# A decoder layer: new orders for the first and the last group of heads and for the attention's drain

## The diff under test

In the drain, the rests of the output projection's weights are made by GpSimd in quarters at steps 26 to 29 of the attention, in place of one piece after it; two output projections stand between the last score and value products, in other PSUM banks (0 and 1); the loops over tiles are written out, and the residual's bias is added two tiles ahead. In the first group, VectorE makes the rests of the output weights and of the values, the turning of a head's scores comes after another half of the next head's queries, and the second group's first queries and the first group's first turned probabilities come before the loop. In the last group, the value products of the group before and of its own stand up to half a group sooner, with their high parts and rests, and GpSimd's rests stand in another order. The diff, cut; ScalarE's lists change in the same way.

```diff
                     qk_split(*qk_split_at(i))
                 if 2 <= i < NI // 2 + 2:
                     clear_shift(i - 2)
+                if i in WO_TURNS:
+                    k = i - WO_TURNS[0]
+                    pool.wait_ge(wo_hi, 1)
+                    minus(wos[:, 0, k], wos[:, 1, k], woraw[:, k]).then_inc(wo_lo, 1)
 
             def wq_low(h, j):
                 pool.wait_ge(wq_hi, h + 1)
                 minus(wqs[:, j, 0], wqs[:, j, 1], wqraw[:, j]).then_inc(wq_lo, 1)
 
 
-            pool.wait_ge(wo_hi, 1)
-            minus(wos[:, 0], wos[:, 1], woraw[:]).then_inc(wo_lo, 1)
+            def biased_residual(t):
+                pool.wait_ge(d_xres[t % 2], 16 * (t // 2) + 16)
+                nc.gpsimd.tensor_tensor(xres[:, t % 2], xres[:, t % 2], outbs[:], ALU.add).then_inc(o_res, 1)
+
+            def rstd1(t):
+                s = t % 2
+                pool.wait_ge(o_ve, t + 1)
+                nc.gpsimd.tensor_tensor(small[:, 64 + s:65 + s], small[:, 62 + s:63 + s], mhalf[:, 0:1],
+                                        ALU.pow).then_inc(o_rstd, 1)
+
+            pool.wait_ge(d_bias, 16)
+            biased_residual(0)
+            biased_residual(1)
             wq_low(0, 0)
             wq_low(1, 1)
-            pool.wait_ge(d_bias, 16)
-            with pool.Fori(0, NT // 2) as u:
-                for s in range(2):
-                    pool.wait_ge(d_xres[s], 16 * u + 16)
-                    nc.gpsimd.tensor_tensor(xres[:, s], xres[:, s], outbs[:], ALU.add).then_inc(o_res, 1)
-                    pool.wait_ge(o_ve, 2 * u + s + 1)
-                    nc.gpsimd.tensor_tensor(small[:, 64 + s:65 + s], small[:, 62 + s:63 + s], mhalf[:, 0:1],
-                                            ALU.pow).then_inc(o_rstd, 1)
+            for t in range(NT):
+                rstd1(t)
+                if t + 2 < NT:
+                    biased_residual(t + 2)
+                if t in (3, 4):
+                    wq_low(t - 1, t - 1)
 
 
             def prob_of(j):
...
-                query_rms(h + 2)
-                add_mask(h + 2, 2)
                 wx_low(h, 0)
-                less_max(h + 2, 2)
                 pool.wait_ge(z_hi, g + 1)
                 minus(vsp[:, 0], vsp[:, 1], VTx[:, g]).then_inc(z_lo, 1)
                 wx_low(h + 1, 1)
+                query_rms(h + 2)
+                add_mask(h + 2, 2)
+                wx_low(h + 2, 2)
+                less_max(h + 2, 2)
+                wx_low(h + 3, 3)
                 over_sum(h + 2, 2)
                 query_rms(h + 3)
-                wx_low(h + 2, 2)
+                base_low(0)
                 add_mask(h + 3, 3)
-                wx_low(h + 3, 3)
+                base_low(1)
                 less_max(h + 3, 3)
-                base_low(0)
+                base_low(2)
                 over_sum(h + 3, 3)
-                for k in range(1, KC):
-                    base_low(k)
-
-            wq_low(2, 2)
-            wq_low(3, 3)
-            attend(0)
-            with pool.Fori(1, XG - 1) as g:
+                base_low(3)
+
+            def first_attend():
+
+                wq_low(4, 0)
+                for j in range(3):
+                    query_rms(j)
+                    add_mask(j, j)
+                    less_max(j, j)
+                    if j < 2:
+                        wq_low(5 + j, 1 + j)
+                    over_sum(j, j)
+                query_rms(3)
+                add_mask(3, 3)
+                less_max(3, 3)
+                over_sum(3, 3)
+                wq_low(7, 3)
+
+            first_attend()
+            attend(1)
+            with pool.Fori(2, XG - 1) as g:
                 finish(g - 1)
                 attend(g)
...
+            a_low(0)
             ot_out(NI - 2)
+            a_low(1)
+            dve.wait_ge(wo_lo, KC)
+            wq_high(0, 0)
+            wq_high(0, 1)
+            layer1a(0)
             norm_out(NI - 2)
+            layer1b(0)
+            layer1a(1)
+            a_low(2)
             ot_out(NI - 1)
-            a_low(0, 0)
+            a_low(3)
             norm_out(NI - 1)
-            a_low(1, 1)
-            layer1a(0, 0)
-            with dve.Fori(1, NT // 2) as u:
-                for s in range(2):
-                    t = 2 * u + s
-                    a_low(t, s)
-                    layer1b(t - 2, s)
-                    layer1a(t - 1, 1 - s)
-                    x1_low(t - 2, s)
-            layer1b(NT - 2, 0)
-            layer1a(NT - 1, 1)
-            x1_low(NT - 2, 0)
-            layer1b(NT - 1, 1)
-            x1_low(NT - 1, 1)
+            layer1b(1)
+            for t in range(2, NT):
+                layer1a(t)
+                if t == 2:
+                    a_low(t + 2)
+                x1_low(t - 2)
+                if 2 < t < NT - 2:
+                    a_low(t + 2)
+                if t in (3, 4):
+                    wq_high(0, t - 1)
+                layer1b(t)
+            x1_low(NT - 2)
+            x1_low(NT - 1)
...
+            def first_wx_low(j):
+                dve.wait_ge(wx_hi, j + 1)
+                tt(wxs[:, j, 1], wxraw[:, j], wxs[:, j, 0].bitcast(F32), ALU.subtract).then_inc(wx_lo, 1)
+
+            def first_z_low():
+                dve.wait_ge(z_hi, 1)
+                tt(vsp[:, 1], VTx[:, 0], vsp[:, 0].bitcast(F32), ALU.subtract).then_inc(z_lo, 1)
+
+            def first_group():
+
+                next_wq(0, 0)
+                mean_square(0, 0)
+                scores_out(0, 0)
+                row_max(0, 0)
+                next_wq(0, 1)
+                first_wx_low(0)
+                row_sum(0, 0)
+                first_wx_low(1)
+                mean_square(0, 1)
+                scores_out(0, 1)
+                row_max(0, 1)
+                next_wq(0, 2)
+                first_wx_low(2)
+                row_sum(0, 1)
+                first_wx_low(3)
+                mean_square(0, 2)
+                scores_out(0, 2)
+                first_z_low()
+                row_max(0, 2)
+                next_wq(0, 3)
+                row_sum(0, 2)
+                mean_square(0, 3)
+                scores_out(0, 3)
+                row_max(0, 3)
...
                 vw_low(f, 3)
                 xt_low(f, 3)
                 row_sum(g, 0)
+                vw_low(f, 4)
+                y_sum(f, 0, 0)
                 mean_square(g, 1)
-                y_sum(f, 0, 0)
+                vw_low(f, 5)
                 scores_out(g, 1)
                 y_sum(f, 0, 1)
+                vw_low(f, 6)
                 row_max(g, 1)
-                vw_low(f, 4)
-                vw_low(f, 5)
+                y_sum(f, 1, 0)
+                vw_low(f, 7)
                 row_sum(g, 1)
-                y_sum(f, 1, 0)
+                y_sum(f, 1, 1)
+                y_sum(f, 2, 0)
                 mean_square(g, 2)
-                vw_low(f, 6)
-                vw_low(f, 7)
                 scores_out(g, 2)
                 row_max(g, 2)
-                y_sum(f, 1, 1)
+                vw_low(g, 0)
+                y_sum(f, 2, 1)
                 row_sum(g, 2)
-                y_sum(f, 2, 0)
+                vw_low(g, 1)
+                y_sum(f, 3, 0)
                 mean_square(g, 3)
                 scores_out(g, 3)
-                y_sum(f, 2, 1)
-                vw_low(g, 0)
+                vw_low(g, 2)
                 row_max(g, 3)
-                vw_low(g, 1)
-                y_sum(f, 3, 0)
-                vw_low(g, 2)
-                row_sum(g, 3)
                 y_sum(f, 3, 1)
                 vw_low(g, 3)
-                for k in range(4):
-                    xt_low(g, k, k % 2)
-                    vw_low(g, 4 + k)
-
-            wq_high(0, 2)
-            wq_high(0, 3)
+                vw_low(g, 4)
+                row_sum(g, 3)
+                xt_low(g, 0, 0)
+                vw_low(g, 5)
+                xt_low(g, 1, 1)
+                vw_low(g, 6)
+                vw_low(g, 7)
+                xt_low(g, 2, 0)
+                xt_low(g, 3, 1)
+
             dve.wait_ge(y_init, NT + 2)
...
+            turn_max(NI - 1)
+            turned(NI - 2, 0)
+            values(NI - 3)
+            turn_att(0)
+            turned(NI - 2, 1)
+            turn_out(NI - 3)
+            turn_att(1)
+            turned(NI - 1, 0)
+            values(NI - 2)
+            pe.wait_ge(wo_lo, KC)
+            out_product(0)
+            turned(NI - 1, 1)
+            turn_out(NI - 2)
+            out_product(1)
+            turn_att(2)
             values(NI - 1)
+            turn_att(3)
 
             def queries(g, j, nh):
 
                         lambda b, k: x1T[:, b, k, nh * 512:(nh + 1) * 512]).then_inc(q_mm, 1)
 
 
-            pe.wait_ge(wo_lo, 1)
-            pe.wait_ge(s_exp, 4 * NI)
-            out_product(0, 0)
+            out_product(2)
             turn_out(NI - 1)
-            with pe.Fori(1, NT // 2) as u:
-                turn_att(2 * u, 0)
-                out_product(2 * u - 1, 1)
-                turn_x1(2 * u - 2, 0)
```

(334 more changed lines are left out.)

189 lines of the change are left out of this document (29 added, 160 removed).

## What the kernel has to compute

```python
x = _layernorm(x + attn(x))     # 32 heads of 16, rope, causal, softmax, out_w, out_b
x = _layernorm(x + xattn(x))    # 32 query heads of 128, 8 key/value heads
x = _layernorm(x + ffn(x))      # base_w plus the two best of 8 experts of rank 16

def xattn(hidden):
    q = rmsnorm(heads(hidden @ q_proj_w.T), q_norm_w)
    k = rmsnorm(repeat(heads(ctx @ k_proj_w.T), 4), k_norm_w)
    v = repeat(heads(ctx @ v_proj_w.T), 4)
    attn = softmax(q @ k.T / sqrt(128) + mask)
    return merge(attn @ v) @ o_proj_w.T
```

## Where the time went without the edit

| | |
|---|---|
| time, median of 3 runs | 785.07 us (783.05 to 787.83) |
| the profiled execution | 787.79 us, span 786.0 us |
| mean granted TensorE clock | 0.975 |
| TensorE busy | 740.2 us (94%) |
| VectorE busy | 508.4 us (65%) |
| ScalarE busy | 396.1 us (50%) |
| GpSimd busy | 371.0 us (47%) |

### Its profile

How to read it: one execution, slowest core, us unless ns; L and a number is a source line. 1 busy time by engine, 2 the same in 40 slices (tenths; PEclk the granted TensorE clock), 3 DMA queues, 4 the chain that set the end, 5 groups by cost and what they waited for, 6 DMA issues and landing times.

```text
span 786.0 us, 12822 instructions
## 1 busy us (share of the span) xinstructions
PE 740.2 (94%) x4504; PEld 534.2 (68%) x4504; DVE 508.4 (65%) x845; ACT 396.1 (50%) x751; POOL 371.0 (47%) x347
## 2 busy tenths in 40 slices
PE   5899999999999788979999999999999999988995
PEld 4788875555555466657777777777777777766873
DVE  4887776877777287236656666566666574668846
ACT  2251126777777534446645576455564665664210
POOL 3632012342100434585574755846657557373708
PEclk9999997999999899999999999999999999997998
DMA  8505990091930013111120110111101002000002
GB/s 326 181 6 101 165 183 2 3 149 23 153 119 32 1 53 95 53 55 41 28 80 13 40 53 27 60 33 40 53 26 53 13 17 90 1 0 1 1 1 107
DMA packets 23154, 48.74 MB, mean 62 GB/s; under 512 B 4622, under 2 KB 5390, under 8 KB 22414
## 3 DMA queue, kind: packets, MB, share of 16 engines
q1 hardware_dynamic: 23114, 48.20, 24.8%
HBM read 33.02 MB, written 2.10 MB: 45 GB/s over the span
## 4 chain that ended last, share of the span: by engine, by line
PE 77%; POOL 9%; DVE 6%; issue 5%; ACT 2%; DMA 1%; POOLq 0%; SPq 0%; DVEq 0%
PE ps L1481 30%; PE ps L1758 11%; PE ps L1485 7%; PE ps L1747 6%; PE ps L1628 4%; PE ps L1705 4%; PE ps L1612 4%; PE ps L1582 3%; PE ps L1615 3%; PE ps L1585 2%; PE ps L1699 2%; POOL fout L616 2%; POOL xres L484 1%; PE ps L1895 1%; POOL small L495 1%
## 5 line engine op out<-in xcount | busy, mean ns | idle before, releaser
L1481 PE MATMUL ps<-x1T,wqs 128*128 128x512 f32 x768 | 191.2, 399 | 1.4 <-DVE x1T L1159 1.4
L1481 PEld LDWEIGHTS ps<-x1T,wqs 128*128 128x128 f32 x768 | 141.8, 190 | 29.7 <-DVE x1T L1159 1.7
L1101 DVE TENSOR_REDUCE small<-ps 128x4 f32<-128x1024 f32 x64 | 78.0, 1223 | 16.5 <-PE ps L1585 15.1
L665 ACT ACTIVATE pt<-ps 128x512 f32<-128x512 f32 x128 | 69.5, 595 | 32.9 <-PE ps L1615 32.1
L764 ACT ACTIVATE sq<-ps 128x512 f32<-128x512 f32 x64 | 38.2, 596 | 94.9 <-PE ps L1481 94.3
L1481 PE MATMUL ps<-ws,xs 128*128 128x512 f32 x288 | 68.8, 398 | 0.8 <-ACT KTx L638 0.8
L495 POOL TENSOR_TENSOR small<-small,mhalf 128x8 f32<-128x8 f32 x32 | 52.5, 1642 | 24.5 <-DVE small L1201 24.5
L1481 PEld LDWEIGHTS ps<-ws,xs 128*128 128x128 f32 x288 | 54.7, 192 | 12.3 <-ACT KTx L638 1.0
L438 POOL COPY vst<-vx 128x128 f32<-128x128 f32 x32 | 9.3, 293 | 111.7 <-PE ps L1628 108.3
L501 POOL TENSOR_TENSOR prob<-prob,maskx 128x512 f32<-128x512 f32 x32 | 41.2, 1286 | 37.8 <-DVE prob L1207 37.8
L1747 PE MATMUL ps<-wxs,vsp 128*128 128x512 f32 x192 | 54.5, 417 | 4.3 <-DVE vwa L1233 4.2
(11 more groups left out here) (178 smaller groups left out, 1448.0 us busy)
## 6 DMA issues: line engine op xcount, KB each, us to landing
stk<-cpt SPq DMA_DIRECT2D x96, 128.0 KB, 6.1
wqraw<-in_wqT SPq DMA_DIRECT2D x32, 256.0 KB, 2.6
wxraw<-in_woT SPq DMA_DIRECT2D x32, 256.0 KB, 2.6
wraw<-in_wqkv SPq DMA_DIRECT2D x3, 1024.0 KB, 11.9
kvraw<-in_wkT SPq DMA_DIRECT2D x2, 1024.0 KB, 6.6
kvraw<-in_wvT SPq DMA_DIRECT2D x2, 1024.0 KB, 10.7
xraw<-in_xT SPq DMA_DIRECT2D x8, 256.0 KB, 6.0
xres<-in_x SPq DMA_DIRECT2D x8, 256.0 KB, 2.7
```

The costliest lines, as they stand in the source:

```text
L665: nc.scalar.activation(pt[:, i % 2, u // 2, u % 2, :, :], heads(ps[:, 4 + u % 2, :], 2), ACT.Exp, scale=0.25).then_inc(s_exp, 1)
L1101: nc.vector.tensor_reduce(heads(top_of(i, c), 2), ps[:, 2 * c:2 * c + 2, :].rearrange("p r (j k) -> p r j k", j=2), AX.X, ALU.max).then_in ...
L1481: last = mm(dst, left(a, k), right(b, k), start=at_ == 0, stop=at_ == len(n) - 1)
```

## Forecast, written ahead of the run

The prediction took TensorE to bound the kernel, with idle time and the slow clock after it to win. 785.1 us less 4.5 (drain) and 5.5 (last group), with zero for the first group, gave 775 us, range 766 to 784.

## Measured

Change in run time: -0.49%.

The changed kernel takes 781.68 us (median of 20 runs, 778.59 to 784.63) against 786.11 us before (20 runs, 781.76 to 788.97): a ratio of 0.9951, with a 95% interval of 0.9934 to 0.9968. The gain of 4.4 us is less than half of the 10 us that was forecast, though the time lies in the range that was given; as a share it is 0.49%, just inside the outcome "within 0.5%", which had a chance of 0.17. Executions of one kernel differ by up to 7 us, and the faster ones have the higher mean granted clock (0.984 to 0.985 in the changed kernel's three fastest, 0.973 in its two slowest), so the parts of the change are compared by stretches of single traces and, where times are given, by ratios with their 95% intervals. The profiled execution has a span of 781.1 us (786.0 before).

A forecast was written before the change was run, and what follows sets the result against it.

The forecast's parts named there:

- The drain: In the attention's drain, TensorE's idle time and slow clock make 5.7 us, of which 4.5 us were counted as gain.
- sum zero: First group: GpSimd's chain gets 2.8 us shorter, but the first head's chain starts 2.9 us later, so no net gain.
- The last group: From 700 to 720 us: 6.1 us TensorE idle and 2.8 us slow clock; 5.5 of 8.9 us counted as gain.
- The way to a slower kernel that the prediction named: First group: the query half ahead of the turning delays every head, 11.5 us; others return 3 us each, giving 790 us.

## Review

### Why the prediction was right in its direction and wrong in its size

The main cause of the measured outcome: the drain's new order gains 8.7 us (53.93 to 45.23), and the last group's new order, which was to gain 5.5 us, costs 2.15 (62.10 to 64.25); the first group's costs about 1 us more. With the new drain alone, both groups as before, the kernel took 777.34 us, ratio 0.9907; with all three parts it took 781.68, ratio 0.9951. That this lies in the range of 766 to 784 us is partly luck: the drain was counted 4.2 us too low, which made up for more than half of the 7.7 us that were missed in the last group.

**The drain: right in the mechanism, counted at half its size.** The prediction took 4.5 us from idle time and slow clock of three windows of 4 us. The idle time was spread over the whole drain: TensorE idled for 9.48 of 53.93 us before (53.93 less 44.45) and for 4.29 of 45.23 after. The other 3.5 us are busy time that shrank (44.45 to 40.94) for the same products, with the granted clock at 0.94 before and 1.00 after: the first projection's twelve matmuls took 4.92 us before, where the windows grant 0.56 to 0.59, and 3.00 after. The term should have been worked out over the stretch, not from its worst windows. How the 8.7 us divide between the earlier weight rests, the projections between the last score products, the other banks and the residual isn't shown; no run takes these apart.

**The first group: "sum zero" was wrong by about 1 us.** The prediction set a GpSimd chain that is 2.8 us shorter against scores that are turned 2.9 us later. The later start was right: the first mean square came 10.53 us after the first query, where it had come after 7.72. The chain became only 2.2 us shorter: from GpSimd's first instruction for head 0 to VectorE's rest of the first turned probabilities it took 32.91 us before (319.34 to 352.25) and 30.70 after (314.39 to 345.09). In it, with rests on VectorE beside it, GpSimd's rest of a query weight took 1.74 us in place of 1.28 and a division 1.45 in place of 1.04, for two heads each. The turning of the probabilities at the end of the group took 0.73 us in place of 0.39. A start 2.8 us later, a chain 2.2 us shorter and a turning 0.34 us longer make the 0.94 us that the group is longer (42.09 to 43.03); the prediction counted neither the slower instructions nor the slower turning. With the turning put back ahead, the first mean square came after 7.77 us again, but the group was only 0.67 us shorter, because the exponential behind it then waited for ScalarE. How the loss divides between the late start, ScalarE's order and GpSimd's longer instructions isn't settled.

Against the kernel with the drain alone the traces give a larger loss, 1.3 us in the group and 1.7 in the query behind it, whose twelve matmuls took 2.99 us there at a granted clock of 1.00, after a wait of 2.94 us, and 4.72 here at 0.60, after one of 5.50. But in the kernel before, with the old order, they took 4.59 us at 0.63, after a wait of 3.29. So these 1.7 us can't be put down to the new order. The times don't show them either: with the new drain and the new first group, and only the last group's old order put back, the median was 777.89 us, against 777.34 with the drain alone.

**The last group: the step that failed.** The prediction counted 5.5 us of TensorE's idle time and slow clock there as gain; the group took 2.15 us more (62.10 to 64.25), and with only the last group's old order put back it took 62.09. TensorE didn't set the end of this stretch: it waited there for the last head's softmax and then for VectorE's rests, and moving its products forward gave it nothing sooner to wait for. The softmax came later instead. TensorE takes its list in order, and one more output (1.36 us) and two more value products (0.68 us each) now stood ahead of the scores of head 2, which began 30.93 us into the stretch in place of 28.21: the last exponential came 52.16 us into the stretch in place of 48.46. With the scores back ahead of the outputs, the values still sooner, and the other engines' orders fitted to that, it came at 48.56, and the stretch took 61.86 us. As those other orders moved too, the late scores are the likely cause of the whole delay, not a cause shown alone. And 61.86 us is the length of before: three traces of the old order took 61.95 to 62.10, so even without the loss the sooner value products were worth 0.1 to 0.2 us. VectorE was less busy, as forecast (14.94 us in place of 17.57 of 20), and TensorE idled longer all the same (7.2 us in place of 6.1): the work from the last exponential to the first output takes 10.9 to 13.6 us in each of five traces. Taking one line out of ScalarE's order there shortened the stretch by 1.2 us, with the exponential where it was.

**The way to a slower kernel that the prediction named**, a query half that delays every head of the first group for 11.5 us, didn't come: the delay was paid once, 2.8 us, and hidden from the second head on by GpSimd's 8.5 to 8.9 us for a head.

### What to carry to other kernels

Idle time of an engine is gain only where the chain that ends the wait can start sooner: follow that chain to its own start before counting, and ask of every product that is moved ahead what now stands behind it in that engine's list. When work is put ahead of a chain on one engine, each engine that takes its list in order has to be fitted to it, or a single early addition holds the whole of it for 6 us. A change of several parts should be taken apart at once: here one part alone gained 0.93% (interval 0.65 to 1.21), the whole 0.49% (0.32 to 0.66).

### What the runs showed of the hardware that was not expected

VectorE and GpSimd slowed each other where both worked from SBUF to SBUF. In the changed kernel's timeline VectorE's rest of an output weight took 1.53 us where it began beside GpSimd's subtraction, and 0.71 a little later; GpSimd's rest, begun beside the first, took 1.74 us, and its division, beside the second, 1.45. With the output weights' rests on GpSimd, as in the kernel with the drain alone, these two took 1.28 and 1.04 us.

```profile
318.99 1.16 POOL L520 TENSOR_TENSOR prob<-prob,small 128x512 f32<-128x512 f32 x1 [0.80 <-DVE small L1274]
319.16 1.53 DVE L1309 TENSOR_TENSOR wxs<-wxraw,wxs 128x512 fp32r<-128x512 f32 x1
320.11 1.74 POOL L390 TENSOR_TENSOR wqs<-wqraw,wqs 128x512 fp32r<-128x512 f32 x1
...
321.69 0.71 DVE L1309 TENSOR_TENSOR wxs<-wxraw,wxs 128x512 fp32r<-128x512 f32 x1
...
321.85 1.45 POOL L525 TENSOR_TENSOR prob<-prob,small 128x512 f32<-128x512 f32 x1
```

The Trainium skill says in "SBUF — State Buffer", section "Who interferes with whom", that a VectorE instruction with two inputs in SBUF contends with a GpSimd instruction that reads SBUF, and that the order of issue decides which one blocks the other. The trace agrees: the longer instruction is each time the one that began second. It is longer by 0.82, 0.46 and 0.41 us, where 0.99, 0.58 and 0.55 us were left of the other. VectorE's rests that read one operand from PSUM don't show this: those of 512 columns took 0.67 to 0.70 us each throughout.
